# Biases carried as the last weight row, and 384 of the 448 scores of a half summed by TensorE

## The chip, the cores and the metric

The kernel runs on one core of a Trainium2 chip. A core has TensorE (matrix products into PSUM), VectorE, ScalarE, GpSimd, and SyncE, which here only issues DMAs; ScalarE issues some as well. The metric is the time of one execution on the device in microseconds. The kernel before takes 294.89 us, the median of 3 runs (294.69 to 295.21).

## The reference

The input is 16 x 512 tokens of 128 float32 numbers. Each token is normalised (mean 0, variance 1, no gain or shift), and two branches are added to it: attention over a window of seven neighbouring tokens, and a mixture of eight small experts of which the two best count.

```python
x = L0_attn_hidden_states                       # (16, 512, 128)
xn = _layernorm(x, axis=-1)                     # eps 1e-5
# attention: 16 heads of 8 numbers, window of 7 (3 to each side)
q = xn @ w_q + b_q;  k = xn @ w_k + b_k;  v = xn @ w_v + b_v
scores = jnp.einsum('bhsd,bhskd->bhsk', q, k_win) * SCALE
scores = jnp.where(valid[None, None], scores, -jnp.inf)
attn = jax.nn.softmax(scores, axis=-1)
out = jnp.einsum('bhsk,bhskd->bhsd', attn, v_win)
attention = out @ w_o + b_o
# experts: 8 of rank 64, the 2 with the largest logits
logits = xf @ Wg.T + bg
top_gates = jax.nn.softmax(top 2 of logits)
h = gelu(jnp.einsum('nd,erd->enr', xf, W1))
eout = 2.0 * jnp.einsum('enr,edr->ned', h, W2)
ffn = sum over the top 2 of top_gates * eout
return x + attention + ffn
```

## The kernel before

Partition p holds 64 neighbouring tokens (its "positions"), and the work goes in eight groups of eight positions, each group in two halves of four. Halo tokens, three to each side of a partition's 64, are loaded and projected once at the start. Each engine runs a list of its own, written out by hand (`body(t)` of each engine), and semaphores tie the lists together; while one group's attention is at work, the group two ahead is projected and the one three ahead normalised. Here is what the change touches:

- **Weights.** `wp` is the projection weight for v, k, q and the gate logits (392 columns), `w1` the experts' first matrix (512). Both are split at the start into a high part in TensorE's fast float32 format and the remainder (`split`, L856). Their DMAs stand on ScalarE's queue, L458 to L466.
- **Projection.** `project_position` (L934) makes one position's v, k, q and logits in PSUM: first a matmul of ones with the bias rows (L936, 264 columns for k, q and logits), then three matmuls of low and high parts (L939). The bias of v is carried through the attention (its weights sum to 1) and goes into the output's bias as b_v @ w_o + b_o (L1108, L888 to L895).
- **Normalised rows.** VectorE (`early_normalise`, groups 0 to 2) or ScalarE (`normalise`) writes `xn`, TensorE transposes it (`transposes`), and ScalarE and VectorE split it into `x_hi` and `x_lo`.
- **Scores.** VectorE multiplies q with the seven keys (`products`, L748): 3584 products a half, eight of which make a score. The 448 scores of half 1 are summed by VectorE (`scores`, L757). Those of half 0 are summed by TensorE in `scores_T` (L980): 32 transposing matmuls, 8 for each of four positions, add up the eight products in PSUM; ScalarE copies the result out (`scores_in`), and four transposes bring it back (L988). Then come maximum, subtraction (VectorE), exponential (ScalarE), sum and inverse (VectorE), the multiplication by the inverse (GpSimd, L413), and the weighted values (VectorE, L802), which TensorE sums and transposes (L1056) and multiplies with `w_out` (L1064).
- **Experts.** TensorE makes the hidden layer (L1024), ScalarE its Gelu, GpSimd multiplies it with the gates (L424), TensorE adds the second layer onto the output's bias (L997, L1002). The gates of a group go through memory: GpSimd `weigh`, transpose on TensorE (L1037), a DMA to `gates_dram` and four DMAs back that spread them (`spread_out`, SyncE).

Of the kernel before, what the change touches and what calls it, by code (L numbers as in the profile page):

```python
# [6 lines left out]
BATCH, SEQ, DIM = 16, 512, 128  # L7
# [6 lines left out]
P = 128  # L14
# [9 lines left out]
GROUP = 8  # L24
# [11 lines left out]
HW = HALF * HEADS  # L36
CHUNKS = EXPERTS * RANK // P
# [16 lines left out]
B_PROJ = W_ALL - DIM  # L54
B_ALL = B_PROJ + DIM
# [32 lines left out]
def attention_and_experts(nc, x, w_proj, b_proj, bv, wo, bo, w1, w2, const, out):  # L88
# [6 lines left out]
    with ExitStack() as ctx:  # L95
# [20 lines left out]
        bias_r = sb("bias_r", [P, B_ALL], f32r)  # L116
# [18 lines left out]
        scT = sb("scT", [P, HD])  # L135
# [37 lines left out]
        bias_raw = early(0, 64, B_ALL)  # L173
        bias_hi = early(0, 64, B_ALL).bitcast(f32r)
        bv_col = early(0, P, 1)
        bv_rep = early(0, P, 64)
# [35 lines left out]
        s_zero = sem("s_zero")  # L212
        s_prep = sem("s_prep")
        s_bvo = sem("s_bvo")
# [25 lines left out]
        s_score = [sem("s_score0"), sem("s_score1")]  # L240
        s_mask = sem("s_mask")
# [214 lines left out]
        def _(act):  # L456
# [3 lines left out]
            act.dma_start(bias_raw[:, 0:B_PROJ], b_proj).then_inc(s_bias, 16)  # L460
            act.dma_start(bias_raw[:, B_PROJ:], bo.rearrange("(a n) -> a n", a=1).broadcast_to([64, DIM]))\
                .then_inc(s_bias, 16)
            act.dma_start(bv_col, bv.rearrange("(p a) -> p a", a=1)).then_inc(s_bias, 16)
            act.dma_start(w1_raw, w1).then_inc(s_w1, 16)
            act.dma_start(w_out[:], wo).then_inc(s_w2in, 16)
            act.dma_start(w2_sb[:], w2.rearrange("(c p) n -> p c n", p=P)).then_inc(s_w2in, 16)  # L466

            def normalise(n):
# [74 lines left out]
            def q_in(t, h):  # L543
# [6 lines left out]
                else:  # L550
                    act.wait_ge(s_prep, PREP_BV_IN)
# [102 lines left out]
        def _(dve):  # L654
            nc.vector.memset(bias_r[:].bitcast(f32), 0.0).then_inc(s_zero, 1)
            nc.vector.memset(gates[:], 0.0).then_inc(s_zero, 1)
            nc.vector.memset(ones_r[:].bitcast(f32), 1.0).then_inc(s_zero, 1)

# [9 lines left out]
            def early_normalise(n):  # L668
# [5 lines left out]
                for j in range(GROUP):  # L674
                    last = nc.vector.tensor_scalar(xn[:, j, :], X[:, n * GROUP + j, :], rstd[:, j:j + 1],
# [84 lines left out]

            def maximum(t, h):
                dve.wait_ge(s_score[h], t + 1)
# [59 lines left out]
            def body(t, odd):  # L822
# [44 lines left out]
            split(wp_hi[:], wp_lo[:], wp_raw, s_wp, 16)  # L867
            dve.wait_ge(s_bias, 16 * 3)
            dve.wait_ge(s_zero, 3)
            proj = slice(0, B_PROJ)  # L870
            prepared(nc.vector.tensor_copy(bias_hi[:, proj], bias_raw[:, proj]), wait=True)
            prepared(nc.vector.tensor_copy(bias_r[0:1, proj], bias_hi[0:1, proj].bitcast(f32)))
            prepared(nc.vector.tensor_tensor(bias_r[32:33, proj], bias_raw[32:33, proj],
                                             bias_hi[32:33, proj].bitcast(f32), ALU.subtract))
# [4 lines left out]
            prepared(nc.vector.tensor_copy(bv_rep, spread(bv_col, [0, 64])))  # L879
# [284 lines left out]
```

## Time and profile before

| | |
|---|---|
| median of 3 runs | 294.89 us (294.69 to 295.21) |
| the profiled execution, its own time | 293.56 us |
| its span, first to last instruction | 291.8 us |
| TensorE (PE) busy | 270.4 us, 93% |
| VectorE (DVE) busy | 255.9 us, 88% |
| GpSimd (POOL) busy | 211.3 us, 72% |
| ScalarE (ACT) busy | 175.6 us, 60% |
| mean granted TensorE clock | 0.988 of full speed |
| chain that ended last | PE 70%, DMA 10%, DVE 9%, POOL 4%, ACT 3% |

All times in the views are microseconds from the start of the span. PE is TensorE's matmuls and PEld its weight loads, which overlap them; matmuls are pipelined, so the time from one's start to the next one's start tells more than its own length. A row of a timeline gives start, duration, engine, line of the kernel, operation, output and inputs, and in square brackets the idle time of the engine ahead of it with what ended that. "The chain of waits" is the work that ended last, followed back from the end.

### The profile page before, as it was taken

What the parts mean: (1) busy time and instruction counts of PE and PEld (TensorE: products, weight loads), DVE (VectorE), ACT (ScalarE), POOL (GpSimd) and SP (SyncE); (2) the same over time, 40 slices, a digit from 0 to 9 for tenths busy, and PEclk for the clock granted to TensorE, in tenths of its full rate; (3) what the DMA queues carried; (4) which work ended last, traced back from release to release, by engine and by line L of the source; (5) the groups of instructions that cost most, each with busy time, mean ns of one, the idle gap of its engine ahead of it and who ended that gap; (6) DMA issues with size and microseconds to landing.
All of it is one profiled execution on the core that took longest, in us unless ns stands there. A gap on an engine that the chain in (4) does not pass through costs nothing.

```text
span 291.8 us, 5357 instructions
## 1 busy us (share of the span) xinstructions
PE 270.4 (93%) x1992; PEld 253.8 (87%) x1992; DVE 255.9 (88%) x341; ACT 175.6 (60%) x431; POOL 211.3 (72%) x246
## 2 busy tenths in 40 slices
PE   2979888997879999999999999999999999999985
PEld 2877678986769989998899889998999899999975
DVE  3867699989997999998899989997999789999993
ACT  1088973993629854894749763985576463844300
POOL 2864427889699999779995999566877689739510
PEclk9979999999999999999999999999999999999979
DMA  6644229001910590158002940257015600590102
GB/s 197 210 136 136 93 73 216 5 0 47 218 32 1 166 201 0 51 147 171 0 1 81 200 88 0 79 124 163 3 73 150 145 2 0 133 224 12 72 0 75
DMA packets 13542, 27.18 MB, mean 93 GB/s; under 512 B 1230, under 2 KB 3020, under 8 KB 13516
## 3 DMA queue, kind: packets, MB, share of 16 engines
q1 hardware_dynamic: 12108, 25.82, 35.1%
q10 hardware_dynamic: 1408, 1.01, 1.2%
q8 instruction: 16, 0.26, 0.4%
q14 instruction: 10, 0.08, 0.1%
HBM read 22.37 MB, written 4.46 MB: 92 GB/s over the span
## 4 chain that ended last, share of the span: by engine, by line
PE 70%; DMA 10%; DVE 9%; POOL 4%; ACT 3%; issue 2%; SPq 1%; POOLq 0%; ACTq 0%
PE ybank L1002 16%; PE chain L1056 15%; PE front L1024 10%; PE front L939 7%; DMA spread_gates<-gates_dram 7%; PE chain L980 6%; PE ybank L1064 4%; PE chain L1024 3%; POOL hid L424 3%; PE chain L939 3%; PE front L922 2%; DMA prod<-in_x_dram 2%; PE front L936 2%; DVE prod L748 1%; DVE qbank L757 1%
## 5 line engine op out<-in xcount | busy, mean ns | idle before, releaser
L424 POOL TENSOR_TENSOR hid<-hid,spread_gates 128x512 f32<-128x512 f32 x64 | 84.7, 1356 | 18.2 <-DMA spread_gates<-gates_dram 15.5
L748 DVE TENSOR_TENSOR prod<-qbank,KV 128x3584 f32<-128x3584 f32 x16 | 62.2, 3889 | 10.0 <-PE chain L1056 7.6
L802 DVE TENSOR_TENSOR prod<-sc,KV 128x3584 f32<-128x3584 f32 (+1 forms) x22 | 63.9, 2929 | 1.6 <-POOL sc L413 1.6
L1002 PEld LDWEIGHTS ybank<-w_sb,hid 128*128 128x128 f32 x512 | 59.7, 192 | 0.7
L1002 PE MATMUL ybank<-w_sb,hid 128*128 128x128 f32 x512 | 59.7, 275 | 0.0
L1056 PE MATMUL chain<-const_sb,prod 128*128 128x128 f32 x448 | 53.3, 278 | 4.2 <-DVE prod L802 4.2
L1056 PEld LDWEIGHTS chain<-const_sb,prod 128*128 128x128 f32 x448 | 51.1, 144 | 6.2 <-DVE prod L802 2.2
L413 POOL TENSOR_TENSOR sc<-sc,srec 128x448 f32<-128x448 f32 x16 | 26.9, 1686 | 17.5 <-DVE srec L794 17.5
L535 ACT ACTIVATE hid<-front 128x512 f32<-128x512 f32 x48 | 28.5, 598 | 11.7 <-PE front L1024 8.1
L567 ACT ACTIVATE oT_sb<-chain 128x512 f32<-128x512 f32 x16 | 9.6, 598 | 40.4 <-PE chain L1056 40.4
L757 DVE TENSOR_REDUCE qbank<-prod 128x448 f32<-128x3584 f32 x8 | 31.1, 3894 | 0.2
L339 POOL TENSOR_TENSOR group_mean<-group_st 128x8 f32<-128x8 f32 x8 | 16.0, 2006 | 19.4 <-DVE group_st L665 19.3
L980 PE MATMUL chain<-const_sb,prod 128*112 128x128 f32 x256 | 29.3, 273 | 0.0
L980 PEld LDWEIGHTS chain<-const_sb,prod 128*112 128x112 f32 x256 | 28.5, 174 | 0.0
L519 ACT ACTIVATE KV<-front 128x256 f32<-128x256 f32 x48 | 19.7, 410 | 6.7 <-PE front L939 5.7
L1024 PE MATMUL front<-x_hi,w_lo 128*128 128x512 f32 x48 | 20.2, 421 | 0.1
L559 ACT ACTIVATE sc<-qbank 128x448 f32<-128x448 f32 x16 | 16.5, 1034 | 5.2 <-DVE qbank L782 5.1
L1024 PE MATMUL front<-x_hi,w_hi 128*128 128x512 f32 x48 | 19.0, 395 | 0.0
L1024 PE MATMUL front<-x_lo,w_hi 128*128 128x512 f32 x48 | 18.9, 394 | 0.0
L577 ACT ACTIVATE scT<-chain 112x512 f32<-112x512 f32 x8 | 4.8, 598 | 23.2 <-PE chain L980 23.2
L339 POOL TENSOR_TENSOR group_rstd<-group_rstd,const_sb 128x8 f32<-128x8 f32 x24 | 16.8, 699 | 1.9
L380 POOL TENSOR_TENSOR X<-X,oT_sb 128x512 f32<-128x512 f32 x14 | 17.7, 1288 | 0.0
(148 smaller groups left out, 569.4 us busy)
## 6 DMA issues: line engine op xcount, KB each, us to landing
spread_gates<-gates_dram SPq DMA_DIRECT2D x32, 512.0 KB, 8.6
X<-in_x_dram SPq DMA_DIRECT2D x8, 512.0 KB, 3.6
out_dram<-X SPq DMA_DIRECT2D x7, 512.0 KB, 2.8
out_dram<-X SPq DMA_DIRECT2D x2, 256.0 KB, 2.1
prod<-in_x_dram SPq DMA_DIRECT2D x2, 168.0 KB, 4.6
prod<-in_w_dram ACTq DMA_DIRECT2D x1, 256.0 KB, 5.5
w_sb<-in_w_dram ACTq DMA_DIRECT2D x1, 256.0 KB, 6.1
gates_dram<-gT SPq DMA_DIRECT2D x8, 32.0 KB, 2.5
```

The costliest lines, as they stand in the source:

```text
L339: nc.gpsimd.tensor_tensor(out, in0, in1, alu).then_inc(done, 1)
L413: nc.gpsimd.tensor_tensor(sc[h][:], sc[h][:], spread(srec[h][:, 0:1], [1, HW], [0, WINDOW]), ALU.mult).then_inc(s_prob, 1)
L424: nc.gpsimd.tensor_tensor(hid[:, i, :], hid[:, i, :], spread_gates[:, m, h * HD:(h + 1) * HD], ALU.mult).then_inc(s_hidg, 1)
L535: act.activation(hid[:, i, :], rounds[i % 3][:], ACT.Gelu).then_inc(s_hid, 1)
L748: nc.vector.tensor_tensor(spread(prod[h][:, 0, 0:1], [DIM, WINDOW], [WINDOW * DIM, HALF], [1, DIM]), spread(qbank[h][:, 0:1], [0, WINDOW], ...
L757: nc.vector.tensor_reduce(qbank[1][:, 0:HALF * WH], spread(prod[1][:, 0, 0:1], [HEAD_DIM, HALF * WH], [1, HEAD_DIM]), AX, ALU.add).then_in ...
L802: last = nc.vector.tensor_tensor(spread(prod[h][:, 0, first * DIM:first * DIM + 1], [HD, WINDOW], [HEAD_DIM, pairs], [1, HEAD_DIM]), sprea ...
L939: last = nc.tensor.matmul(bank[:, 0:width], a, b[:, 0:width], start=False, stop=i == 2, skip_group_check=True)
L980: last = nc.tensor.matmul(chain[0][0:WH, j * P:(j + 1) * P], p, ident, is_transpose=True, start=d == 0, stop=d == HEAD_DIM - 1)
L1002: last = nc.tensor.matmul(ybank[h][:, j * DIM:(j + 1) * DIM], hid[:, h * CHUNKS + m, j * P:(j + 1) * P], w2_sb[:, m, :], start=False, stop ...
L1024: last = nc.tensor.matmul(rounds[i % 3][:], a[:, m * P:(m + 1) * P], c[:, h * HALF:(h + 1) * HALF, :], start=a is w1_lo, stop=a is w1_hi a ...
L1056: last = nc.tensor.matmul(chain[h][:, j * P:(j + 1) * P], prod[h][:, k, j * DIM:(j + 1) * DIM], ident, is_transpose=True, start=k == 0, st ...
```

## The change

The change has three parts.

- **Biases as a weight row.** A normalised row sums to zero, so its last number is minus the sum of the other 127. The last row of each weight matrix is therefore subtracted from the other 127, and the 128th number of a normalised row becomes a constant 1, set once by VectorE (L657, L658 of the new kernel; each later normalisation writes 127 numbers only). The 128th weight row holds the bias of v, k, q and logits, and zero for `w1`. The bias matmul of each position goes, and so do the three steps that made its rows. The last rows of both matrices come as `w_end`: one DMA copies its 904 numbers to 127 partitions, a second one zeros to the 128th. Ahead of each split VectorE subtracts them.
- **Output bias.** As v now has its bias, the output's is b_o alone: the matmul b_v @ w_o and the addition go, and b_o is loaded four times over, 512 wide, to 64 partitions.
- **Scores of half 0.** TensorE sums 384 of the 448 scores, in three pieces of 128 (24 matmuls and three transposes back), and VectorE the last 64 (`scores_left`, a reduction of 512 products), after TensorE's are in place and ahead of the maximum.

```diff
+TURNED = 3
+TAIL = HALF * WH - TURNED * P
...
+            act.dma_start(w_last[0:FREE, :], w_end[0:1, :].broadcast_to([FREE, W_ALL + CHUNKS * P]))\
+                .then_inc(s_wp, 16)
+            act.dma_start(w_last[FREE:P, :], w_end[1:2, :]).then_inc(s_wp, 16)
             act.dma_start(w1_raw, w1).then_inc(s_w1, 16)
+            act.dma_start(bias_raw, bass.AP(bo.tensor, 0, [[0, 64], [0, HALF], [1, DIM]])).then_inc(s_bias, 16)
...
-                    last = act.activation(xn[:, j, :], X[:, bass.ds(n * GROUP + j, 1), :], ACT.Identity,
+                    last = act.activation(xn[:, j, 0:FREE], X[:, bass.ds(n * GROUP + j, 1), 0:FREE], ACT.Identity,
...
-                act.activation(scT[0:WH, :], chain[0][0:WH, :], ACT.Copy).then_inc(s_scT_sb, 1)
+                act.activation(scT[:], chain[0][:, 0:TURNED * P], ACT.Copy).then_inc(s_scT_sb, 1)
...
+            nc.vector.memset(xn[:, :, FREE:DIM], 1.0).then_inc(s_one, 1)
+            nc.vector.memset(halo_xn[:, :, FREE:DIM], 1.0).then_inc(s_one, 1)
...
+            def scores_left(t):
+
+                dve.wait_ge(s_score[0], t + 1)
+                nc.vector.tensor_reduce(qbank[0][:, TURNED * P:HALF * WH],
+                                        spread(prod[0][:, TURNED * P * HEAD_DIM // HD, TURNED * P * HEAD_DIM % HD:],
+                                               [HEAD_DIM, TAIL], [1, HEAD_DIM]),
+                                        AX, ALU.add).then_inc(s_score_left, 1)
...
-            def split(hi, lo, raw, arrived, count):
+            def split(hi, lo, raw, end, arrived, count):
 
                 dve.wait_ge(arrived, count)
+                prepared(nc.vector.tensor_tensor(raw, raw, end, ALU.subtract), wait=True)
                 prepared(nc.vector.tensor_copy(hi, raw), wait=True)
...
+            split(wp_hi[:], wp_lo[:], wp_raw, w_last[:, 0:W_ALL], s_wp, 16 * 3)
...
+            split(w1_hi[:], w1_lo[:], w1_raw, w_last[:, W_ALL:], s_w1, 16)
...
-                nc.tensor.matmul(bank[:, DIM:width], ones_r[:], bias_r[:, 0:width - DIM],
-                                 start=True, stop=False, skip_group_check=True)
                 for i, (a, b) in enumerate(((hi, wp_lo), (lo, wp_hi), (hi, wp_hi))):
-                    last = nc.tensor.matmul(bank[:, 0:width], a, b[:, 0:width], start=False,
-                                            stop=i == 2, skip_group_check=True)
+                    last = nc.tensor.matmul(bank[:, 0:width], a, b[:, 0:width], start=i == 0, stop=i == 2)
...
-                for j in range(HALF):
+                for c in range(TURNED):
                     for d in range(HEAD_DIM):
-                        p = bass.AP(prod[0][:].tensor, j * WINDOW * DIM + d,
-                                    [list(prod[0][:].ap[0]), [HEAD_DIM, WH]])
-                        last = nc.tensor.matmul(chain[0][0:WH, j * P:(j + 1) * P], p, ident,
+                        p = bass.AP(prod[0][:].tensor, c * P * HEAD_DIM + d,
+                                    [list(prod[0][:].ap[0]), [HEAD_DIM, P]])
+                        last = nc.tensor.matmul(chain[0][:, c * P:(c + 1) * P], p, ident,
                                                 is_transpose=True, start=d == 0, stop=d == HEAD_DIM - 1)
...
-                for j in range(HALF):
-                    last = nc.tensor.transpose(qbank[0][:, j * WH:(j + 1) * WH],
-                                               scT[0:WH, j * P:(j + 1) * P], ident[0:WH, 0:WH])
+                for c in range(TURNED):
+                    last = nc.tensor.transpose(qbank[0][:, c * P:(c + 1) * P], scT[:, c * P:(c + 1) * P], ident)
```

The order of the DMAs on ScalarE's queue at the start, before (each row is output, input, and partitions x elements; `prod` is a buffer that serves as scratch until the loop, `in_w_dram` is w1):

```order
L458 DMA const_sb<-in_const_dram 128x234
L459 DMA prod<-in_w_proj_dram 128x392
L460 DMA prod<-in_b_proj_dram 64x264
L461 DMA prod<-in_b_o_dram 64x128
L463 DMA prod<-in_b_v_dram 128x1
L464 DMA prod<-in_w_dram 128x512
L465 DMA w_out<-in_w_o_dram 128x128
```

and now:

```order
L459 DMA const_sb<-in_const_dram 128x234
L460 DMA prod<-in_w_proj_dram 128x392
L461 DMA prod<-in_w_end_dram 127x904
L463 DMA prod<-in_w_end_dram 1x904
L464 DMA prod<-in_w_dram 128x512
L465 DMA prod<-in_b_o_dram 64x4x128
L466 DMA w_out<-in_w_o_dram 128x128
```

The two copies of `in_w_end_dram` stand where three small copies of biases stood, and ahead of w1 and of the output's weights.

VectorE at the start, from the halo's statistics to the first low part, before (`wp_hi` and `wp_lo` are the split weights, `xn` the normalised rows):

```order
L865 BN_STATS halo_st<-prod 128x6 x6
L859 CAST wp_hi<-prod 128x392
L860 TENSOR_TENSOR wp_lo<-prod,wp_hi 128x392
L871 CAST prod<-prod 64x264
L872 CAST bias_r<-prod 1x264
L873 TENSOR_TENSOR bias_r<-prod 1x264
L675 TENSOR_SCALAR xn<-X,group_rstd,group_shift 128x128 x8
L665 BN_STATS group_st<-X 128x6 x8
```

and now, with the waits of each row:

```order
L879 BN_STATS halo_st<-prod 128x6 [waits s_halo]
L879 BN_STATS halo_st<-prod 128x6 x5
L872 TENSOR_TENSOR prod<-prod 128x392 [waits s_wp]
L873 CAST wp_hi<-prod 128x392 [waits s_prep]
L874 TENSOR_TENSOR wp_lo<-prod,wp_hi 128x392 [waits s_prep]
L676 TENSOR_SCALAR xn<-X,group_rstd,group_shift 128x127 [waits s_norm]
L676 TENSOR_SCALAR xn<-X,group_rstd,group_shift 128x127 x7
```

The subtraction at L872 waits for all three copies that count on `s_wp`, and the normalisation of group 0 stands behind it; the three bias steps are gone.

TensorE in a stage, from the attention output of half 1 over the scores to the first projected positions, before:

```order
L1056 MATMUL chain1<-const_sb,prod1 128x128 x28
L1064 MATMUL ybank0<-w_out,oT_sb0 128x128 x4
L980 MATMUL chain0<-const_sb,prod0 112x128 x32
L1064 MATMUL ybank1<-w_out,oT_sb1 128x128 x4
L988 MATMUL qbank0<-const_sb,scT 112x112 x4
L1037 MATMUL chain0<-const_sb,gates 128x128
L936 MATMUL front0<-bias_r,ones_r 128x264
L939 MATMUL front0<-wp_lo,x_hi0 128x392
L939 MATMUL front0<-wp_hi,x_lo0 128x392
L939 MATMUL front0<-wp_hi,x_hi0 128x392
```

and now:

```order
L1052 MATMUL chain1<-const_sb,prod1 128x128 x28
L1060 MATMUL ybank0<-w_out,oT_sb0 128x128 x4
L979 MATMUL chain0<-const_sb,prod0 128x128 x24
L1060 MATMUL ybank1<-w_out,oT_sb1 128x128 x4
L987 MATMUL qbank0<-const_sb,scT 128x128 x3
L1033 MATMUL chain0<-const_sb,gates 128x128
L939 MATMUL front0<-wp_lo,x_hi0 128x392
L939 MATMUL front0<-wp_hi,x_lo0 128x392
L939 MATMUL front0<-wp_hi,x_hi0 128x392
```

Nothing changes places on TensorE: eight of the 32 matmuls of the scores, one of the four transposes and one of a position's four matmuls are gone. On VectorE the new reduction stands between the reduction of half 1 and the first maximum.

## Rows read from the trace of the kernel before

**Rows 1.** Busy time by engine in one stage: window, length, busy (instructions), clock, DMA.

```profile
155.86:187.56 31.70, 31.62 (x242) 29.89 (x241) 29.32 (x36) 22.14 (x56) 27.29 (x29) 1.00 0.36 86
```

**Rows 2.** Waits of VectorE over the span: total us, times, longest.

```profile
DVE prod L748 <- PE chain L1056: 7.6, 10, 1.7
DVE ssum L790 <- ACT sc L559: 3.0, 5, 1.2
DVE xn L675 <- POOL group_shift L370: 2.5, 1, 2.5
DVE prod L748 <- ACT qbank L552: 2.1, 1, 2.1
```

**Rows 3.** Timeline of VectorE in that stage.

```profile
170.52 3.89 DVE L748 TENSOR_TENSOR prod<-qbank,KV 128x3584 f32<-128x3584 f32 x1 [0.67 <-PE chain L1056]
```

**Rows 4.** Timeline of TensorE at 86 us.

```profile
86.65 0.33 PE L1037 MATMUL chain<-const_sb,gates 128*128 128x128 f32 x1 [2.02 <-POOL gates L405]
```

**Rows 5.** Timeline of TensorE, one position projected.

```profile
182.56 0.28 PE L936 MATMUL front<-bias_r,ones_r 128*128 128x264 f32 x1
182.68 0.34 PE L939 MATMUL front<-wp_lo,x_hi 128*128 128x392 f32 x1
```

**Rows 6.** Chain of waits in order of time: start, duration, engine, line.

```profile
141.53 3.06 PE chain L1056 x28
...
145.48 3.49 PE chain L980 x32
...
149.86 0.40 PE qbank L988 x4
```

**Rows 7.** Groups of VectorE's instructions by form: busy us, mean ns.

```profile
L757 DVE TENSOR_REDUCE qbank<-prod 128x448 f32<-128x3584 f32 x8 | 31.1, 3894 | 0.2
...
L776 DVE TENSOR_REDUCE smax<-qbank 128x64 f32<-128x448 f32 x16 | 9.9, 616 | 0.1
```

**Rows 8.** Timeline of VectorE at the start.

```profile
9.51 0.35 DVE L859 CAST wp_hi<-prod 128x392 fp32r<-128x392 f32 x1
9.89 0.57 DVE L860 TENSOR_TENSOR wp_lo<-prod,wp_hi 128x392 fp32r<-128x392 f32 x1
...
11.52 2.14 DVE L675 TENSOR_SCALAR xn<-X,group_rstd,group_shift 128x128 f32<-128x128 f32 x8
```

**Rows 9.** DMA issues: queue, count, KB each, median us to landing.

```profile
spread_gates<-gates_dram SPq DMA_DIRECT2D x32, 512.0 KB, 8.6
X<-in_x_dram SPq DMA_DIRECT2D x8, 512.0 KB, 3.6
out_dram<-X SPq DMA_DIRECT2D x7, 512.0 KB, 2.8
out_dram<-X SPq DMA_DIRECT2D x2, 256.0 KB, 2.1
prod<-in_x_dram SPq DMA_DIRECT2D x2, 168.0 KB, 4.6
...
gates_dram<-gT SPq DMA_DIRECT2D x8, 32.0 KB, 2.5
...
prod<-in_x_dram SPq DMA_DIRECT2D x2, 22.5 KB, 4.8
...
prod<-in_b_v_dram ACTq DMA_DIRECT2D x1, 0.5 KB, 5.6
```

**Rows 10.** The page's count of DMA packets.

```profile
DMA packets 13542, 27.18 MB, mean 93 GB/s; under 512 B 1230, under 2 KB 3020, under 8 KB 13516
```

**Rows 11.** Busy time by engine in three windows; last: clock, DMA share, GB/s.

```profile
3.00:4.00 1.00, 0.00 (x0) 0.00 (x0) 0.00 (x0) 0.00 (x0) 0.00 (x0) 1.00 1.01 393
...
18.00:20.00 2.00, 2.00 (x8) 2.00 (x8) 0.00 (x0) 1.02 (x6) 1.84 (x3) 0.50 0.09 37
...
44.00:46.00 2.00, 2.00 (x20) 1.82 (x18) 2.00 (x3) 1.42 (x4) 1.70 (x2) 1.00 1.05 245
```

**Rows 12.** Timeline of SyncE's queue at the start.

```profile
5.05 25.76 SPq L289 DMA_DIRECT2D X<-in_x_dram  x7
```

More of the change, by code:

```diff
@@ L53 @@
 W_ALL = 3 * DIM + EXPERTS
-B_PROJ = W_ALL - DIM
-B_ALL = B_PROJ + DIM
+FREE = DIM - 1
 NORM_STEPS = 10
@@ L85, in projected, with attention_and_experts @@
     return n * GROUP + j + 1
-def attention_and_experts(nc, x, w_proj, b_proj, bv, wo, bo, w1, w2, const, out):
+def attention_and_experts(nc, x, w_proj, w1, w_end, wo, bo, w2, const, out):
     f32, f32r = mybir.dt.float32, mybir.dt.float32r
@@ L172, in attention_and_experts @@
         w1_raw = early(0, P, CHUNKS * P)
[L173 to L176, printed above, removed]
+        w_last = early(0, P, W_ALL + CHUNKS * P)
+        bias_raw = early(0, 64, HD)
+        bias_hi = early(1, 64, HD).bitcast(f32r)
         halo_xn = early(1, P, HALO, DIM)
@@ L481, in normalise_halo @@
                 for j in range(HALO):
-                    last = act.activation(halo_xn[:, j, :], XH[:, j, :], ACT.Identity,
+                    last = act.activation(halo_xn[:, j, 0:FREE], XH[:, j, 0:FREE], ACT.Identity,
                                           bias=shift[:, j:j + 1], scale=rstd[:, j:j + 1])
@@ L674, in early_normalise @@
                 for j in range(GROUP):
-                    last = nc.vector.tensor_scalar(xn[:, j, :], X[:, n * GROUP + j, :], rstd[:, j:j + 1],
+                    last = nc.vector.tensor_scalar(xn[:, j, 0:FREE], X[:, n * GROUP + j, 0:FREE], rstd[:, j:j + 1],
                                                    shift[:, j:j + 1], ALU.mult, ALU.add)
@@ L878, in _ @@
             low_part(0, 0)
-            prepared(nc.vector.tensor_copy(bv_rep, spread(bv_col, [0, 64])))
-            assert prep[0] == PREP_BV
-            split(w1_hi[:], w1_lo[:], w1_raw, s_w1, 16)
+            split(w1_hi[:], w1_lo[:], w1_raw, w_last[:, W_ALL:], s_w1, 16)
             assert prep[0] == PREP_W1
@@ L886, in _ @@
             choose(0)
-            dve.wait_ge(s_bvo, 1)
-            full = slice(B_PROJ, B_ALL)
-            prepared(nc.vector.tensor_tensor(bias_raw[:, full], qbank[1][0:64, 0:DIM], bias_raw[:, full],
-                                             ALU.add), wait=True)
-            prepared(nc.vector.tensor_copy(bias_hi[:, full], bias_raw[:, full]), wait=True)
-            prepared(nc.vector.tensor_copy(bias_r[0:1, full], bias_hi[0:1, full].bitcast(f32)))
-            prepared(nc.vector.tensor_tensor(bias_r[32:33, full], bias_raw[32:33, full],
-                                             bias_hi[32:33, full].bitcast(f32), ALU.subtract))
+            dve.wait_ge(s_bias, 16)
+            dve.wait_ge(s_zero, 3)
+            prepared(nc.vector.tensor_copy(bias_hi, bias_raw), wait=True)
+            prepared(nc.vector.tensor_copy(bias_r[0:1, :], bias_hi[0:1, :].bitcast(f32)))
+            prepared(nc.vector.tensor_tensor(bias_r[32:33, :], bias_raw[32:33, :],
+                                             bias_hi[32:33, :].bitcast(f32), ALU.subtract))
             assert prep[0] == PREP_ALL
@@ L996, in experts_out @@
                     pe.wait_ge(s_y_sb, 2 * t + h - 1)
-                nc.tensor.matmul(ybank[h][:], ones_r[:],
-                                 spread(bias_r[:, B_PROJ:B_PROJ + 1], [0, HALF], [1, DIM]),
-                                 start=True, stop=False, skip_group_check=True)
+                nc.tensor.matmul(ybank[h][:], ones_r[:], bias_r[:], start=True, stop=False, skip_group_check=True)
                 for j in range(HALF):
@@ L1107, in _ @@
             pe.wait_ge(s_w2in, 16 * 2)
-            nc.tensor.matmul(qbank[1][0:64, 0:DIM], bv_rep, w_out[:], start=True, stop=True)\
-                .then_inc(s_bvo, 1)
             project_halo()
```

44 lines of the change are left out of this document (18 added, 26 removed).

## The prediction

> **What bounds the kernel now.** I read the busy shares of single stages first, then the chain of waits, then VectorE's waits, and last the start of the program with its DMAs. In the loop a stage (one of the eight groups of tokens) takes 31.70 us, of which TensorE is busy 31.62 and VectorE 29.32 [rows 1]: TensorE has no idle time, and VectorE's own waits are few. What is left of them is waits for TensorE (10 waits, 7.6 us) and for ScalarE's exponentials (5 waits, 3.0 us) [rows 2]; one of the first kind is seen at 170.52, ahead of the products of a new group [rows 3]. So TensorE bounds the loop, with VectorE some 1.7 us a stage behind it (31.70 less its small gaps of 0.7 and its 29.32). The stretch up to 86.65 is another matter: there the chain runs through the start, then through the first gates' round trip to memory, and TensorE still waits 2.02 us for GpSimd's gates at 86.65 [rows 4]. What delays the start therefore delays everything, and what TensorE saves ahead of 86.65 inside the loop buys nothing.
>
> **TensorE in the loop.** The bias matmul of a position starts 0.12 us ahead of the next one [rows 5], so eight of them are 0.96 us a stage. The 32 transposing matmuls of the scores last 3.49 us, 0.109 each; 24 of them 2.62, a saving of 0.87. They load 128 columns each where they loaded 112, but the 28 of the attention output, with 128 columns, also run at 3.06/28 = 0.109 [rows 6], so I charge nothing; the other end would be a load that grows with its columns, 8/7 of 2.62, which takes back 0.37. The four transposes back cost 0.40 [rows 6], three 0.30. Together 1.93 us a stage. Behind 86.65 there are five projections (groups 3 to 7) and five sets of scores (stages 2 to 6) before the tail: 5 x 0.96 + 5 x 0.97 = 9.65 us.
>
> **VectorE in the loop.** It gets one more reduction a stage, of 512 products to 64 scores. The 3584-element reduction takes 3.894 us and the one of 448 takes 0.616 [rows 7], a slope of 1.05 ns, so about 0.68. The reduction waits for TensorE's scores; the first maximum, which waits for them now, has no wait for TensorE among VectorE's, so this one is free; behind it stand both maxima, the exponentials and GpSimd's multiplication. Six stages cost 4.1 us. VectorE can only run as much faster as its waits allow: 7.6 + 3.0 = 10.6 [rows 2] less 4.1 gives 6.5, and the bound now passes from TensorE to VectorE in stages 1 to 3. I take 6.2, since a few tenths of waiting will stay. In the last stage VectorE is alone on the path and the new reduction costs its full 0.68. Loop and tail: -6.2 + 0.7 = -5.5 us, between -8 (all of TensorE's saving less the tail, if more of VectorE's idle time is used) and 0 (the rival below).
>
> **The start.** VectorE casts the projection weights at 9.51 and is done with the bias rows just before 11.52 [rows 8]. The change inserts a subtraction over 392 elements ahead of the cast, like the one at 9.89: +0.57, and takes out the three bias steps between 10.46 and 11.52: -1.06. Its two small memsets lie ahead of the wait for the first tokens. The subtraction over w1 (about 0.7) lies in front of a wait for GpSimd of 2.5 us [rows 2]. The bias matmuls of the first projection go: three at half clock, 0.22 each, five at 0.12, and two of the halo's on the path, 0.3: -1.6.
>
> What decides is **the copy of one row of weights to 127 partitions**, for which the subtraction has to wait. It carries 127 x 3616 B = 459 KB. How many DMA engines share it? A copy posts one small packet per engine at its end. SyncE issues 61 copies, ScalarE 8 [rows 9] (lines 458 to 466); with 16 each that is 1104, and with the 128 four-byte packets of the bias column 1232. The page counts 1230 packets under 512 B [rows 10]. The two that are missing fit the two copies of 22.5 KB, which have 15 rows: they ran on 15 engines. All 69 copies, of 128, 112, 64 and 15 rows, thus fit equal shares: as many engines up to 16 as divide the rows. 127 is prime, so equal shares leave one engine. The rows also fit "16, or as many as there are rows"; I go by equal shares since no copy of this trace had unequal ones, and keep the other as a rival.
>
> The Trainium skill, "DMA: Bandwidth & Descriptors", section "Why a DMA increments its semaphore by 16 and not by 1", says that on this path the copy runs on the largest number of engines up to 16 that divides its slowest dimension, and names 127 partitions as a case of one engine; by it the result is near 309 us, by the other reading near 289. The trace agrees as far as its 15-row copies go, and has no copy of 127 rows.
>
> One engine's rate: from 3 to 4 us the DMAs move 393 GB/s at a busy share of 1.01 [rows 11] is 24.3 GB/s an engine; the copies that spread the gates reach 245 at 1.05, from 44 to 46 us [rows 11], 14.6. At 24.3 the copy takes 18.9 us, at 14.6 31.5. I take 24.3: it is the window of 4 KB pieces, nearest to these of 3.6 KB. The same engine carries a sixteenth of all the rest: of constants and weights (313 KB) 20 KB, of the first tokens and the halo (893 KB) 57 KB, and of each further load of X 33 KB. Seven of these go out in 25.76 us one behind another [rows 12]; each is now held up on this engine, so some four fall in the stretch. That is 0.21 MB or 8.8 us. From the first packets at 2 us: 2 + 18.9 + 8.8, about 29.5 us, instead of 9.51: **+20.0**.
>
> TensorE has then idled from 13 to 33 us. After its short gaps from 13 to 16.5 the granted clock stood at 0.50 from 18 to 20 [rows 11], the 1.2 GHz level; the engine will come back cold, and eight transposes (1.1 us at full speed) and the first position (0.35) double: +1.5. Nothing behind absorbs the delay: normalising, the first projection, the choice of experts, the gates' DMA and every later stage hang on it in turn, while X has long landed.
>
> **The sum**, against the profiled execution's own 293.56 us: +20.0 + 0.57 - 1.06 + 1.5 - 1.6 = +19.4 for the start, -5.5 for loop and tail: 307.5. The median of the runs lies 1.33 above that execution, so 308.8 us. The changed bias of the output (matrix product gone, a wider cast) works in the 2.1 us in which VectorE waits for ScalarE ahead of its first products [rows 2]: nothing. ScalarE's copy of the scores is narrower (384 columns for 512) and its normalisation writes 127 numbers for 128; it is busy 22.14 of the stage's 31.70 us [rows 1]: nothing either.
>
> **Rivals.**
> - *All engines take the copy.* For it: a trace in which every large copy is fast; against it: the 15-row copies. Then 0.49 MB more pass all engines, 1.3 us at 393 GB/s, and there is no cold start: 1.3 + 0.57 - 1.06 - 1.6 = -0.8, with -5.5 and +1.33 that gives 288.6. This is the case that ends faster; it decides from the point at which the copy lands before about 15 us.
> - *One engine, at the gates' rate.* For it: those copies also read one row again and again; against it: there 16 engines do so at once, here one. 2 + 31.5 + some 12 for all of X's loads is 46 us, 16.5 later: 325.
> - *One engine, and nothing comes back in the loop*, because VectorE, and GpSimd behind it, already bound the stages and the new reduction eats what it frees. Against it: VectorE's waits are for TensorE by name [rows 2]. 308.8 + 5.5: 314.
>
> **Chances and range.** The forecast has 0.74, the rate of the gates 0.06, no gain in the loop 0.06, all engines 0.13, and 0.01 something within the noise. The likeliest time is 309 us. Its own range: with no load of X in the copy's way it lands at 22 us, 7.5 earlier, and with 2.5 more from the loop that is 299; with two loads of X more, and the loop's saving halved, 316. From 298 to 319 it holds nearly all of the forecast and the 314 case, close to 0.8; the other side, near 289, stays out. A measurement here can't tell changes under 0.2%, 0.6 us. Faster 0.13, within it 0.01, slower 0.86.
>
> **What would show it.** One engine: VectorE's subtraction of the weights waits some 18 us for a DMA, ending near 29.5; TensorE is idle between its warm-up and then; the copy's landing time in the DMA view is over 25 us; the DMA busy share in that stretch falls to near a sixteenth between loads of X; packets under 512 B drop by 15 for the copy. The loop: no bias matmuls, scores in 24 matmuls of 0.109, a stage of about 30.6 us in stages 1 to 3 with VectorE near its full share and TensorE with gaps of 0.5 to 1 us, and near 30 later. The forecast is wrong if the copy lands near 9 us, if stages stay at 31.7, or if transposing matmuls take over 0.12 us each.

## The result, and the profile after

The changed kernel takes 308.61 us, the median of 4 runs (308.46 to 309.69), against 295.05 (294.69 to 295.92, 4 runs) for the kernel before on the same chip: a ratio of 1.046, 95% interval 1.043 to 1.050. It is 13.6 us slower, and the forecast was 309. Its profiled execution took 308.71 us, span 306.9.

The first view to open is VectorE's timeline of the start (start, duration, line, operation, shapes, and in brackets the idle time ahead of it with what ended it):

```profile
10.25 1.26 DVE L879 BATCH_NORM_STATS2 halo_st<-prod 128x6 f32<-128x128 f32 x6 [3.85 <-DMA prod<-in_x_dram]
30.45 0.57 DVE L872 TENSOR_TENSOR prod<-prod 128x392 f32<-128x392 f32 x1 [18.95 <-DMA prod<-in_w_end_dram]
31.06 0.37 DVE L873 CAST wp_hi<-prod 128x392 fp32r<-128x392 f32 x1
...
31.94 2.12 DVE L676 TENSOR_SCALAR xn<-X,group_rstd,group_shift 128x127 f32<-128x127 f32 x8
```

L872 is the new subtraction. It stood still for 18.95 us, and a DMA of `in_w_end_dram` released it. The cast that was at 9.51 is at 31.06, and normalising has moved from 11.52 [rows 8] to 31.94: **20.42 us later**. The chain of waits gives the same copy as one link (start, us, what):

```profile
2.24 28.19 DMA prod<-in_w_end_dram
```

How few DMA engines did it can be read in two places. The first is the count of small packets, one for each engine of each copy as the prediction counts them. Before it was 1230 [rows 10], of which 128 were the bias column's. Now:

```profile
DMA packets 13638, 27.64 MB, mean 90 GB/s; under 512 B 1072, under 2 KB 2990, under 8 KB 13614
```

SyncE's 61 copies and the six others of ScalarE make 61 x 16 - 2 + 6 x 16 = 1070. Two are left for the two copies of `w_end`, one each. The second is the share of the 16 DMA engines that is busy (the last two columns; ahead of them the granted TensorE clock; the five pairs before are busy us and instructions of PE, PEld, DVE, ACT and POOL):

```profile
16.00:20.00 4.00, 0.00 (x0) 0.00 (x0) 0.00 (x0) 0.00 (x0) 0.00 (x0) 0.50 0.32 102
20.00:24.00 4.00, 0.00 (x0) 0.00 (x0) 0.00 (x0) 1.28 (x1) 0.00 (x0) 0.50 0.65 218
24.00:28.00 4.00, 0.00 (x0) 0.00 (x0) 0.00 (x0) 0.00 (x0) 0.00 (x0) 0.50 0.06 25
```

From 24 to 28 us no compute engine works, the share is 0.06, a sixteenth, and 25 GB/s move: one engine at work and the rest of the core waiting for it.

The loop did get faster. The times at which VectorE begins the products of each group (L749) make the stages:

| group | 0 | 1 | 2 | 3 | 4 | 5 | 6 | 7 |
|---|---|---|---|---|---|---|---|---|
| before, us | 32.66 | 75.48 | 107.13 | 138.81 | 170.52 | 202.21 | 233.89 | 259.31 |
| after, us | 53.05 | 97.02 | 127.36 | 158.21 | 188.54 | 218.08 | 248.15 | 274.14 |
| stage before | 42.81 | 31.65 | 31.68 | 31.70 | 31.69 | 31.68 | 25.42 | |
| stage after | 43.96 | 30.34 | 30.85 | 30.33 | 29.54 | 30.07 | 25.99 | |

Stages 1 to 5 take 30.23 us in the mean where they took 31.68. The window of stage 3, beside that of a stage of before [rows 1]:

```profile
158.29:188.62 30.33, 30.07 (x224) 27.97 (x223) 29.65 (x38) 21.52 (x56) 27.26 (x30) 1.00 0.37 86
```

VectorE is busy 29.65 of 30.33 us, which leaves the small gaps between its instructions; TensorE, which had 31.62 of 31.70, has fallen to 30.07. Its gaps are 0.26 us, less than the 0.5 to 1 that the prediction named as a sign: the two engines need nearly the same time. VectorE's waits (us in total, times, longest) tell the same:

```profile
DVE prod L872 <- DMA prod<-in_w_end_dram: 19.0, 1, 19.0
...
DVE prod L749 <- PE chain L1052: 1.3, 3, 0.4
```

Its 7.6 us of waiting for TensorE [rows 2] are down to 1.3, and the 3.0 for the exponentials are gone. The page's chain has turned from PE 70% to this, where both engines appear and the copy alone is 9%:

```profile
PE 36%; DVE 28%; DMA 16%; POOL 9%; ACT 7%; issue 3%; ACTq 0%; SPq 0%; POOLq 0%; DVEq 0%
```

### The profile page after: what moved, and what is told of

It is laid out like the page before. It is cut to its first block, busy times and chain, and to the rows that moved or that the text cites. A ratio compares the mean times of both kernels' runs of the same rounds, so it can differ in the third digit from the quotient of the medians.

```text
span 306.9 us, 5077 instructions
## 1 busy us (share of the span) xinstructions
PE 258.3 (84%) x1848; PEld 239.3 (78%) x1848; DVE 260.1 (85%) x348; ACT 171.2 (56%) x431; POOL 210.5 (69%) x246
## 2 busy tenths in 40 slices
DMA packets 13638, 27.64 MB, mean 90 GB/s; under 512 B 1072, under 2 KB 2990, under 8 KB 13614
## 4 chain that ended last, share of the span: by engine, by line
PE 36%; DVE 28%; DMA 16%; POOL 9%; ACT 7%; issue 3%; ACTq 0%; SPq 0%; POOLq 0%; DVEq 0%
PE chain L1052 9%; DMA prod<-in_w_end_dram 9%; DVE prod L749 8%; POOL hid L425 7%; PE front L1020 7%; PE ybank L998 7%; DVE prod L814 6%; DMA spread_gates<-gates_dram 5%; DVE qbank L758 5%; PE front L939 3%; PE chain L1020 2%; PE front L925 2%; POOL g_sum L390 1%; PE ybank L1060 1%; DMA gates_dram<-gT 1%
## 5 line engine op out<-in xcount | busy, mean ns | idle before, releaser
L749 DVE TENSOR_TENSOR prod<-qbank,KV 128x3584 f32<-128x3584 f32 x16 | 62.1, 3886 | 3.1 <-ACT qbank L551 1.7
L1052 PE MATMUL chain<-const_sb,prod 128*128 128x128 f32 x448 | 53.4, 278 | 6.8 <-DVE prod L814 6.7
L1052 PEld LDWEIGHTS chain<-const_sb,prod 128*128 128x128 f32 x448 | 51.0, 144 | 9.3 <-DVE prod L814 4.0
L925 PE MATMUL front<-const_sb,xn 128*128 128x128 f32 x64 | 10.6, 300 | 23.1 <-DVE xn L676 22.3
L925 PEld LDWEIGHTS front<-const_sb,xn 128*128 128x128 f32 x64 | 7.4, 151 | 27.4 <-issue 26.0
L979 PE MATMUL chain<-const_sb,prod 128*128 128x128 f32 x192 | 22.8, 275 | 0.0
L979 PEld LDWEIGHTS chain<-const_sb,prod 128*128 128x128 f32 x192 | 22.1, 193 | 0.0
L1020 PE MATMUL front<-x_hi,w_lo 128*128 128x512 f32 x48 | 21.1, 440 | 0.5 <-ACT hid L536 0.5
L939 PE MATMUL front<-wp_lo,x_hi 128*128 128x392 f32 x48 | 17.8, 371 | 2.8 <-DVE x_lo L684 2.8
L1020 PE MATMUL front<-x_lo,w_hi 128*128 128x512 f32 x48 | 19.5, 407 | 0.0
```

What stands on the lines that cost most here:

```text
L749: nc.vector.tensor_tensor(spread(prod[h][:, 0, 0:1], [DIM, WINDOW], [WINDOW * DIM, HALF], [1, DIM]), spread(qbank[h][:, 0:1], [0, WINDOW], ...
L925: last = nc.tensor.transpose(front[h][:, j * P:(j + 1) * P], xn[:, h * HALF + j, :], ident)
L939: last = nc.tensor.matmul(bank[:, 0:width], a, b[:, 0:width], start=i == 0, stop=i == 2)
L979: last = nc.tensor.matmul(chain[0][:, c * P:(c + 1) * P], p, ident, is_transpose=True, start=d == 0, stop=d == HEAD_DIM - 1)
L1020: last = nc.tensor.matmul(rounds[i % 3][:], a[:, m * P:(m + 1) * P], c[:, h * HALF:(h + 1) * HALF, :], start=a is w1_lo, stop=a is w1_hi a ...
L1052: last = nc.tensor.matmul(chain[h][:, j * P:(j + 1) * P], prod[h][:, k, j * DIM:(j + 1) * DIM], ident, is_transpose=True, start=k == 0, st ...
```

## The experiments

The main theory: the whole loss is the copy of one row to 127 partitions, which runs on one DMA engine, and the rest of the change is a gain of 5 to 7 us. Rivals: the slowness comes from reading one row of memory 127 times; part of it is something else in the new start; the loop's gain has another source.

**The same copy in two pieces, 112 and 15 partitions.**

```diff
-            act.dma_start(w_last[0:FREE, :], w_end[0:1, :].broadcast_to([FREE, W_ALL + CHUNKS * P]))\
-                .then_inc(s_wp, 16)
+            for a, b in ((0, 112), (112, FREE)):
+                act.dma_start(w_last[a:b, :], w_end[0:1, :].broadcast_to([b - a, W_ALL + CHUNKS * P]))\
+                    .then_inc(s_wp, 16)
```

> The copy of the weights' last row is cut into 112 and 15 partitions; all else is the changed kernel. Theory 'engines' (a copy runs on as many DMA engines as divide its rows; 127 leaves one): the pieces run on 16 and 15 engines, land near 10 us instead of 30.4, the subtraction starts near 11.5 (behind the halo's statistics), TensorE doesn't go cold, and the time falls by some 19 from the wait and 2 to 3 from the clock: 286 to 289 us, faster than the kernel before by 2 to 3%. Rival 'hot row' (the copy is slow since it reads one row of memory 127 times): still lands near 30, 308 us.

Measured: 288.05 us (287.77 to 289.48), a ratio of 0.980 to the kernel before (0.973 to 0.987). VectorE's start, and the packets:

```profile
9.61 1.26 DVE L880 BATCH_NORM_STATS2 halo_st<-prod 128x6 f32<-128x128 f32 x6 [3.09 <-DMA prod<-in_x_dram]
10.79 0.55 DVE L873 TENSOR_TENSOR prod<-prod 128x392 f32<-128x392 f32 x1
...
DMA packets 13668, 27.64 MB, mean 97 GB/s; under 512 B 1102, under 2 KB 3020, under 8 KB 13644
```

The subtraction has no wait in brackets, and the packets rose by 30: 16 for 112 rows and 15 for 15 rows, where there had been one. The same bytes from the same row are used 19.7 us earlier. This kernel is the fastest of the study, 6.4 us under the 294.41 us that the kernel before took beside it.

**127 different rows of memory, one copy.** `w_end` holds the row 127 times, and the copy reads each once.

```diff
-            act.dma_start(w_last[0:FREE, :], w_end[0:1, :].broadcast_to([FREE, W_ALL + CHUNKS * P]))\
-                .then_inc(s_wp, 16)
-            act.dma_start(w_last[FREE:P, :], w_end[1:2, :]).then_inc(s_wp, 16)
+            act.dma_start(w_last[0:FREE, :], w_end[0:FREE, :]).then_inc(s_wp, 16)
+            act.dma_start(w_last[FREE:P, :], w_end[FREE:P, :]).then_inc(s_wp, 16)
```

> The changed kernel, but the 127 rows of the copy are read from 127 different rows of memory (the host lays the row out 127 times), still in one copy of 127 partitions. Theory 'engines': one engine all the same, subtraction starts near 30, 308 us; packets under 512 B stay 1072. Rival 'hot row': the copy lands near 10 and the time is 286 to 290.

Measured: 310.66 us (one run), and

```profile
31.01 0.57 DVE L871 TENSOR_TENSOR prod<-prod 128x392 f32<-128x392 f32 x1 [19.51 <-DMA prod<-in_w_end_dram]
```

The wait is as long as before. Reading one address again and again is not what costs: this rival falls. Packets under 512 B are 1072 again. The time is 2 us above the changed kernel's; 0.6 of it is the later subtraction, and another part is stage 1, which took 32.14 us here and 30.34 there (more on this below).

**122 and 5 partitions**: a number between one engine and sixteen.

```diff
-            for a, b in ((0, 112), (112, FREE)):
+            for a, b in ((0, 122), (122, FREE)):
```

> The changed kernel with the copy cut into 122 and 5 partitions. 122 is 2 x 61. Theory 'largest number up to 16 that divides the rows': two engines and five; packets under 512 B are 1078 (1102 with 112 and 15, 1072 with 127); 61 rows an engine take 9.1 us at 24.3 GB/s, with the other traffic it lands near 16: 294 to 297 us. Rival 'all or nothing' (an uneven number of rows goes to one engine): lands near 30, 308 us.

Measured: 298.16 us (one run).

```profile
DMA packets 13644, 27.64 MB, mean 93 GB/s; under 512 B 1078, under 2 KB 2996, under 8 KB 13620
...
11.96 1.26 DVE L880 BATCH_NORM_STATS2 halo_st<-prod 128x6 f32<-128x128 f32 x6 [5.51 <-DMA prod<-in_x_dram]
19.21 0.57 DVE L873 TENSOR_TENSOR prod<-prod 128x392 f32<-128x392 f32 x1 [5.99 <-DMA prod<-in_w_end_dram]
```

1078 is 1070 and 2 + 5 + 1: two engines took the 122 rows and five the 5 rows, the largest numbers up to 16 that divide them. "As many engines as there are rows" would have given 16 for 122. The landing was 3 us later than expected, and the time missed its range of 294 to 297 with it; the halo's tokens came later too (5.51 us of waiting for them instead of 3.85). It would fit that their share on those two engines is delayed as well, but no run separates this.

**X's later loads held back until the copy has landed.**

```diff
+            sp.wait_ge(s_wp, 16 * 3)
```

ahead of SyncE's seven loads of X.

> The changed kernel, with the loads of groups 1 to 7 of X held back until the copy has landed. Tests the term 'the engine's share of X' (8.8 us in the prediction, of which 6.3 are loads of groups 1 and later): the copy should land near 24 us instead of 30.4; group 1 then arrives late by 1 to 2 us for its statistics: 303 to 305 us. If X didn't stand in the copy's way, it lands at 30 as before and the time is 309 to 311.

Measured: 304.5 us (one run).

```profile
25.26 0.57 DVE L873 TENSOR_TENSOR prod<-prod 128x392 f32<-128x392 f32 x1 [13.99 <-DMA prod<-in_w_end_dram]
...
25.59 22.59 SPq L291 DMA_DIRECT2D X<-in_x_dram  x7
```

The copy landed 5.2 us earlier. That is X's part on that engine: four loads' 0.132 MB at 24.3 GB/s would be 5.4 (the expectation's 6.3 was too much: in the prediction's term four loads are 5.4). The rest is the copy itself with the constants and the first tokens, 0.459 + 0.077 MB in some 23 us since its issue at 2.24, 23.3 GB/s.

**The kernel before with the copy added**: nothing uses the row, but the weights' cast waits for it.

```diff
+            act.dma_start(w_last[0:P - 1, :], w_end[0:1, :].broadcast_to([P - 1, W_ALL + CHUNKS * P]))\
+                .then_inc(s_wp, 16)
+            act.dma_start(w_last[P - 1:P, :], w_end[1:2, :]).then_inc(s_wp, 16)
...
-            split(wp_hi[:], wp_lo[:], wp_raw, s_wp, 16)
+            split(wp_hi[:], wp_lo[:], wp_raw, s_wp, 16 * 3)
```

> The kernel before, with nothing changed but the two copies of the weights' last row added at their place in the queue and waited for ahead of the first cast; their data is not used. Theory 'engines': the cast moves from 9.5 to about 30.4, TensorE goes cold: 295.05 + 20.9 + 2 to 3 = 318 us, and that is 9 to 10 above the changed kernel, of which 6.4 are its loop and the rest its shorter start. Rival (the loss of the changed kernel sits in the new arithmetic of the start, not in the copy): 295 to 300.

Measured: 315.60 us (315.05 to 317.33), a ratio of 1.072 (1.065 to 1.078).

```profile
30.13 0.36 DVE L863 CAST wp_hi<-prod 128x392 fp32r<-128x392 f32 x1 [18.73 <-DMA prod<-in_w_end_dram]
```

The copy alone makes the kernel before 7% slower, and the rest of the change is worth 315.60 - 308.61 = 7.0 us beside it (7.4 by the two ratios). I had expected 9 to 10, and 318 for this kernel.

**Each half of the change by itself**, both without the slow copy: first the biases (the kernel of the first experiment with the scores of before):

```diff
-                for c in range(TURNED):
+                for j in range(HALF):
...
-                    scores_left(t)
```

then the scores (the kernel before with 24 matmuls, three transposes and the reduction of 64):

```diff
-                for j in range(HALF):
+                for c in range(TURNED):
...
+                    scores_left(t)
```

> The biases in the weight row, with the copy cut into 112 and 15 partitions, but all 448 scores of half 0 summed by TensorE as in the kernel before. Theory (the loop is bound by whichever of TensorE and VectorE has more): TensorE needs 31.70 - 0.96 = 30.74 us a stage, VectorE 29.65, so stages of 30.74: 0.4 more than with both parts in stages 1 to 3, 0.7 to 1 more in stages 4 to 6, less 0.68 in the tail: 290 to 291.5 us against 288.05 with both. Rival (VectorE alone bounds the loop, and the new reduction costs what it adds): faster than with both parts, 284 to 286.

> The kernel before with only the scores' part: 384 of 448 scores by TensorE, 64 by VectorE. Theory: stages of 31.70 - 0.97 = 30.73 on TensorE, VectorE 30.33, five of them, less 0.68 in the tail: 4.2 us faster, 290 to 291.5. Together with the bias part alone (about 4.8 in the loop) that is more than the 6.4 that both bring, since with both VectorE takes over at 30.33. Rival (the scores' part gives nothing, VectorE's reduction eats it): 294 to 296.

Measured: 290.34 us (290.18 to 290.83), ratio 0.988 (0.981 to 0.994), for the biases; 291.10 us (289.27 to 292.91), ratio 0.988 (0.984 to 0.991), for the scores. What is left of VectorE's waits for TensorE, biases first:

```profile
DVE prod L750 <- PE chain L1050: 5.4, 9, 1.3
```

```profile
DVE prod L751 <- PE chain L1070: 3.5, 7, 0.6
```

| kernel | mean of stages 1 to 5, us | less than before |
|---|---|---|
| before | 31.68 | |
| biases only | 30.84 | 0.84 |
| scores only | 30.80 | 0.88 |
| both (112 + 15) | 30.27 | 1.41 |

Alone, each comes near what it takes from TensorE (0.96 and 0.97 by the prediction). Together they bring 1.41, less than 0.84 + 0.88: VectorE's waits for TensorE run out first, 1.4 us in all with both parts. In whole times the two ratios would make 0.975 against 0.980 measured, a difference that the intervals don't resolve.

These means rest on one profiled execution each, and stage 1 is not steady: in the seven kernels of this study with the same loop as the changed one it took 30.3 to 30.4 us four times and 32.0 to 32.3 three times (distinct rows, X held, and the warm-up of 236 below), for a reason that stays open. Stages 3 to 5 are steady. There the seven have means of 29.98 to 29.99, against 31.69 before, 30.79 with the biases only and 30.73 with the scores only: 0.90 and 0.96 alone and 1.71 together. The sum of the parts is more than both bring here too, but only by 0.15 us a stage.

**A longer warm-up of TensorE**, to weigh the term for the cold engine: the changed kernel with 160 and then 236 of the transposes that run before the first data, instead of 48.

```diff
-WARM_UP = 48
+WARM_UP = 236
```

> The changed kernel with 160 instead of 48 transposes in TensorE's warm-up, so that it works (26 us of them) until the weights are there. Theory (the cold start costs what the prediction said, 1.5 us, or with the second dip at 52 to 56 us up to 3): clock 1.00 from 34 us on, 305.5 to 307 us. Rival (the clock isn't on the path, ScalarE and VectorE set the pace there): 308.6.

> The changed kernel with 236 warm-up transposes in place of 48; nothing else differs. At the 0.10 us that one of them took when there were 160 they end near 32.7 us, about 1.5 us ahead of the first transposes of rows at 34.21, so TensorE has no long idle stretch behind its warm-up. Theory (the prediction's term): the cold engine costs 1.5 us at the start; then the granted clock reads 1.00 from 32 to 44 us where it read 0.50 to 0.73, the gates' DMA that went out at 59.01 goes out near 57.5, and the median is 307.1. Rival: the start is paced by VectorE, ScalarE and GpSimd behind the normalised rows and not by TensorE's clock, so with the clock up the gates' DMA still goes out near 59 and the median stays at 308.6.

With 160 the time was 308.76 us (307.7 to 309.46). This run doesn't tell the two apart: the warm-up ended at 25 us, TensorE then idled 9.25, and the clock was down again from 32 to 42 us. The expectation, 305.5 to 307, was missed. With 236 it was 307.5 (305.83 to 308.91), ratio 1.042 (1.036 to 1.048). Windows of that run:

```profile
32.00:36.00 4.00, 1.35 (x11) 0.90 (x9) 4.00 (x17) 1.49 (x4) 0.59 (x4) 1.00 0.39 119
36.00:40.00 4.00, 3.41 (x18) 3.10 (x19) 2.20 (x4) 4.00 (x18) 3.61 (x7) 1.00 0.48 145
40.00:44.00 4.00, 4.00 (x23) 3.35 (x21) 3.65 (x17) 3.32 (x15) 0.23 (x2) 1.00 0.46 135
```

and of the changed kernel:

```profile
32.00:36.00 4.00, 1.79 (x8) 1.57 (x8) 3.65 (x18) 0.60 (x1) 0.30 (x2) 0.50 0.41 120
36.00:40.00 4.00, 2.50 (x8) 2.38 (x8) 3.06 (x5) 3.46 (x11) 3.53 (x9) 0.50 0.48 147
40.00:44.00 4.00, 4.00 (x18) 4.00 (x18) 3.62 (x16) 3.23 (x16) 0.26 (x2) 0.73 0.45 131
```

Now the clock stands at 2.4 GHz where it was at 1.2, and the gates' first DMA leaves early (SyncE's queue, the changed kernel first, then the 236):

```profile
59.01 0.54 SPq L299 DMA_DIRECT2D gates_dram<-gT  x1
```

```profile
56.97 0.54 SPq L299 DMA_DIRECT2D gates_dram<-gT  x1
```

That is 2.04 us, of which 0.37 came from an earlier landing (normalising at 31.57 for 31.94): 1.67 us between these two points. It isn't the price of the cold start alone: the last logits of group 0 were copied 2.47 us earlier behind normalising (10.34 us for 12.81), and then 0.80 was given back, since in this kernel too the clock fell later on, to 0.59 from 48 to 52 us:

```profile
48.00:52.00 4.00, 3.15 (x10) 2.77 (x11) 1.76 (x4) 3.38 (x10) 3.61 (x7) 0.59 0.01 2
```

The median shows 1.1 us less, and the ranges overlap. In the profiled execution the lead was 1.69 us at the products of group 1 (95.33 for 97.02) and gone at those of group 2 (127.59 for 127.36): GpSimd waited 2.66 us in stage 1 for the spread gates to land where it had waited 2.01, and VectorE 1.4 for the exponentials. So the clock's cost at the start is shown; that it reaches the end is not.

## Why the prediction came out right, step by step

| step | predicted, us | measured, us |
|---|---|---|
| copy lands | 29.5, +20.0 | 30.4, +20.9 |
| up to normalising | +19.5 | +20.4 |
| from there to the gates' first DMA | -0.1 | +1.1 |
| start, all | +19.4 | +21.6 |
| from that DMA to the last group's products | -6.2 | -6.7 |
| the tail | +0.7 | +0.3 |
| profiled execution | 307.5 | 308.7 |
| median | 308.8 | 308.6 |

The measured lines: 11.52 to 31.94 for normalising, 37.45 to 59.01 for the DMA, (274.14 - 59.01) - (259.31 - 37.45) for the loop, and (306.9 - 274.14) - (291.8 - 259.31) for the tail. The near hit of the median owes something to luck, since its errors cancel: the start was 2.2 us dearer than its sum, and the loop (0.5), the tail (0.4) and the step from profile to median (1.4) took that back.

- **One engine: right, and shown.** Packets, the share of 0.06, and the copies of 112 + 15 and 122 + 5 rows all count engines as equal shares. The Trainium skill, "DMA: Bandwidth & Descriptors", section "Why a DMA increments its semaphore by 16 and not by 1", states this rule for the number of engines, with 127 partitions as a case of one; the trace agrees at 127, 122, 15, 5 and 1 rows.
- **Its rate: right.** 24.3 GB/s was taken, 23 to 25 measured. The gates' 14.6 was no guide, and the experiment with distinct rows shows that the repeated read didn't matter.
- **What shares the engine: right in kind, a little short.** X's part was 5.2 us for 5.4; the landing came 0.9 late all the same.
- **From normalising to the gates' first DMA: wrong by 1.2 us.** The forecast was +1.5 for the cold engine and -1.6 for the bias matmuls, the measured sum +1.1. The stretch falls into two parts at ScalarE's `w_sb` row, which stands right behind the last logits of group 0 (its start, the changed kernel first, then the kernel before):

```profile
44.75 0.64 ACT L635 ACTIVATE w_sb<-w_sb 128x512 f32<-128x512 f32 x1
```

```profile
24.14 0.64 ACT L636 ACTIVATE w_sb<-w_sb 128x512 f32<-128x512 f32 x1
```

| kernel | bias matmuls | up to `w_sb`, us | from there, us | all, us |
|---|---|---|---|---|
| before | yes | 12.62 | 13.31 | 25.93 |
| before, with the copy | yes | 14.46 | 13.32 | 27.78 |
| scores only | yes | 11.06 | 13.32 | 24.38 |
| changed | no | 12.81 | 14.26 | 27.07 |
| changed, warm-up 160 | no | 13.55 | 13.09 | 26.64 |
| changed, warm-up 236 | no | 10.34 | 15.06 | 25.40 |
| 112 + 15 | no | 11.64 | 14.26 | 25.90 |

- **Not foreseen: a second fall of the granted clock**, to 0.59 and 0.56 from 52 to 56 us:

```profile
52.00:54.00 2.00, 2.00 (x7) 1.56 (x6) 0.95 (x1) 1.90 (x5) 1.79 (x2) 0.59 0.01 4
54.00:56.00 2.00, 2.00 (x7) 1.56 (x6) 2.00 (x1) 1.04 (x2) 0.00 (x0) 0.56 0.00 0
```

It falls on the experts' matmuls ahead of the gates' DMA. The same list with a warm-up of 160 has no such fall and takes 13.09 us for this part where the changed kernel takes 14.26: 1.17 us. The 112 + 15 kernel has it between 30 and 36 us (0.83, 0.50 and 0.82 in windows of 2 us). What brings it on stays open.

- **The bias matmuls: a term of the right sign, mis-sized.** -1.6 was said. The kernel before with the copy (L640) and the changed kernel with a warm-up of 160 (L635) ran this stretch at nearly the same granted clock (0.50 up to 40 us, 1.00 from 44 to 58), one with the bias matmuls and one without:

```profile
40.00:44.00 4.00, 4.00 (x15) 4.00 (x14) 3.38 (x15) 1.86 (x9) 0.51 (x2) 0.52 0.41 133
52.00:56.00 4.00, 3.29 (x17) 2.55 (x17) 1.78 (x4) 3.82 (x11) 2.81 (x6) 1.00 0.01 4
...
46.56 0.65 ACT L640 ACTIVATE w_sb<-w_sb 128x512 f32<-128x512 f32 x1
...
59.88 0.54 SPq L299 DMA_DIRECT2D gates_dram<-gT  x1
```

```profile
40.00:44.00 4.00, 4.00 (x14) 4.00 (x14) 3.61 (x16) 2.57 (x13) 0.27 (x2) 0.53 0.52 164
52.00:56.00 4.00, 3.90 (x19) 2.95 (x18) 2.34 (x2) 3.82 (x10) 2.40 (x4) 1.00 0.02 4
...
45.50 0.64 ACT L635 ACTIVATE w_sb<-w_sb 128x512 f32<-128x512 f32 x1
...
58.59 0.54 SPq L299 DMA_DIRECT2D gates_dram<-gT  x1
```

They took 27.78 and 26.64 us: -1.14, of which 0.91 is ahead of `w_sb`. The subtraction over w1 and the output's bias differ too, so this is the price of the bias part as a whole. At full clock the scores-only kernel and the warm-up of 236 differ by 0.72 up to `w_sb`. One reason for less than -1.6 can be read from the chain of waits: without the bias matmuls a position takes TensorE 0.54 us at full clock, no more than the 0.54 that ScalarE's three copies of its results take, and the chain passes to ScalarE. In the 112 + 15 kernel one position reads:

```profile
22.44 0.30 ACT KV L521
22.75 0.17 ACT KV L523
22.91 0.07 ACT logit L527
```

The kernel before and the 112 + 15 kernel, 25.93 and 25.90, look alike because the latter gains 0.98 us up to `w_sb` and loses 0.95 behind it, where its clock fell a second time.

- **The cold engine: about the right size.** Added to the kernel before, which has the bias matmuls in both cases and no second fall, the copy made the stretch 27.78 - 25.93 = 1.85 us longer; 1.5 was said. It isn't the same everywhere: in the changed kernel the clock was back some 1.6 us earlier than with the warm-up of 160, and `w_sb` came 0.74 us earlier. The price was made up of the transposes and one position; in the trace more than four positions ran at 0.50, so its size fits better than its parts.
- **The loop: right in its mechanism, mis-sized by half a microsecond.** The stages came as said, about 30.6 in 1 to 3 (30.34, 30.85, 30.33) and near 30 later (29.54, 30.07). A transposing matmul with 128 columns loaded takes 0.112 in the chain, not 0.109, so the larger load costs 24 x 0.003 = 0.07 us a stage at most; the other end that was kept for it, 0.37, is out:

```profile
224.73 2.69 PE chain L979 x24
...
228.32 0.33 PE qbank L987 x3
```

- **VectorE's new reduction: right.** 0.68 was said, and this is one of eight alike:

```profile
170.95 0.68 DVE L765 TENSOR_REDUCE qbank<-prod 128x64 f32<-128x512 f32 x1
```

- **The tail: not measured well enough to tell.** It was to cost its full 0.68 and the two profiles differ by 0.27. The seven kernels with the same loop and tail take 32.49 to 34.22 us for it, so 0.27 is no price. In the two long ones (122 + 5 rows and the warm-up of 160) the granted clock was low for longer near the end: 0.72, 0.50 and 0.64 in the three windows of 3 us from 18 us behind the last group's products, against 0.93, 0.50 and 1.00 in the changed kernel.
- **Profile to median: wrong.** 1.33 us was added because the profiled execution of before lay so far under its median; that of after lies 0.10 over its own.
- **The rivals.** The price of "all engines take the copy", 288.6, is what the repaired kernel runs at (288.05). The total holds; its terms cancel in part: up to the gates' first DMA it was 0.75 us later than before where -0.8 was said, and the step from profile to median was 0.1 for 1.3. "Nothing comes back in the loop", 314, falls with the stages and with the kernel before plus copy, which is the 315.60 us that such a loop gives.
- **Slips in the sums.** 0.21 MB at 24.3 GB/s is 8.6 us, not 8.8 (the landing of 29.5 goes with 8.6). All of TensorE's saving less the tail is -9.0, not -8. Two more loads of X and half of the loop's saving make 314.6, not 316. None of them moves the forecast or the range of 298 to 319.

## What to carry to other kernels

Before a copy to fewer than 128 partitions goes on the path of a kernel's start, look for the largest number up to 16 that divides its rows: 127 had one engine and 122 two; 112 + 15 costs one more copy and here gives 20 us back. Count the small packets of the page against the copies issued: it tells how many engines each had. And a good change can be buried by how its data are brought in: the same arithmetic was 4.6% slower or 2% faster by the shape of one copy. When a small term of a start is checked, compare kernels whose granted clock ran alike there: 25.93 against 25.90 us looked like no gain, and the pair with like clocks showed 1.14.

## What was not expected of the hardware

ScalarE's queue was held up by the 127-row copy. Its issue of the next copy, one row of the same input, took 11.28 us, and only then could it go on:

```profile
1.68 0.54 ACTq L461 DMA_DIRECT2D prod<-in_w_end_dram  x1
2.24 11.28 ACTq L463 DMA_DIRECT2D prod<-in_w_end_dram  x1
13.55 0.37 ACTq L464 DMA_DIRECT2D prod<-in_w_dram  x1
```

With 112 + 15 rows both pieces were issued in 1.17 us and the one-row copy in 0.23. ScalarE's first own instruction, the load of a table, began at 20.10, right behind its last issue. Its first work on data waits for the normalised rows of 31.94 us, so the hold-up cost nothing here; in a kernel whose ScalarE issues a copy like this and has work ready next to it, that work would be expected to wait. SyncE's loads of X stretched too, from 25.76 us for seven [rows 12] to 36.06, and with 112 + 15 rows they took 26.93. That each is held up on the one engine that the copy occupies would fit; the runs show only that the undivided copy stretches them.
